# Products of ones by ones in four waits of TensorE near the end of a decoder layer

### What does this kernel compute?

```python
x = x + linear_attention(_layernorm(x))            # 16 heads, causal
x = x + cross_attention(_layernorm(x), ctx, mask)  # 77 context rows
h = _layernorm(x)
shared = _ln(silu(h @ sw1 + sb1) * (h @ sw2 + sb2)) @ sw3 + sb3    # all tokens
h_moe = h[index_b, index_t]                                       # 512 tokens
e = argmax(sigmoid(h_moe @ eg_w.T + eg_b) + exp_bias)
expert = _ln(silu(h_moe @ ew1[e] + eb1[e]) * (h_moe @ ew2[e] + eb2[e])) @ ew3[e] + eb3[e]
shared[index] = shared[index] * w_shared + expert * w_expert
x = x + shared
```

### What does the change do?

A helper issues `n` products of a 128x128 tile of ones with 512 columns of ones (bf16) into `bank[3]`, whose last reader has finished by then. It is called with 7 before the `y_products` of unit 8, with 4 before the gate products of the second expert unit, with 6 before the last `z_features` and with 3 before the last `y_products`. Nothing reads what the products write.

```diff
+            def keep_clock(pe, n):
+                pe.wait_ge(rank_read, 1)
+                for _ in range(n):
+                    pe.matmul(bank[3][:, :], ones16[:, :], ones16[:, 0:1].to_broadcast([P, 512]), start=True, stop=True)
...
                 if q == FIRST_M:
                     z_features(pe, q - 1)
+                    keep_clock(pe, 7)
                     y_products(pe, q - 1)
+                if q == FIRST_M + 1:
+                    keep_clock(pe, 4)
+                if q == NU:
+                    keep_clock(pe, 6)
                 for half in range(2):
...
                 if q == GATHERED:
                     route_ranks(pe)
+                if q == NU:
+                    keep_clock(pe, 3)
                 if q != FIRST_M:
                     y_products(pe, q - 1, expert, load_expert if q == FIRST_M - 1 else None)
```

### What did one profiled run look like?

How to read it: one execution, slowest core, us unless ns; L and a number is a source line. 1 busy time by engine, 2 the same in 40 slices (tenths; PEclk the granted TensorE clock), 3 DMA queues, 4 the chain that set the end, 5 groups by cost and what they waited for, 6 DMA issues and landing times. The chain is left out here.

```text
span 378.1 us, 10671 instructions
## 1 busy us (share of the span) xinstructions
PE 358.2 (95%) x3514; PEld 256.3 (68%) x3514; DVE 296.5 (78%) x922; ACT 163.0 (43%) x394; POOL 279.7 (74%) x414
## 2 busy tenths in 40 slices
PE   8999999999999999999999999999999999997881
PEld 4565777777777777767777777778766656654551
DVE  2588788898998899898989878887756678789572
ACT  1553453453465355445435623443456445431130
POOL 5237988776678876777876788898978889578455
PEclk9999999999999999999999999999999999999896
DMA  8993781300300120031221013004000232248650
GB/s 252 329 311 80 223 264 32 73 16 16 69 20 29 29 60 16 16 79 66 83 43 43 16 28 74 16 18 84 16 31 15 83 100 94 74 135 287 212 195 23
DMA packets 39309, 34.50 MB, mean 91 GB/s; under 512 B 4505, under 2 KB 38456, under 8 KB 39256
## 3 DMA queue, kind: packets, MB, share of 16 engines
q1 hardware_dynamic: 36392, 29.54, 27.4%
q0 software_dynamic: 1312, 3.37, 2.8%
q10 hardware_dynamic: 1552, 0.92, 0.9%
HBM read 17.55 MB, written 12.60 MB: 80 GB/s over the span
## 5 line engine op out<-in xcount | busy, mean ns | idle before, releaser
L1656 POOL TENSOR_TENSOR s_t<-s_t,causal 128x512 f32<-128x512 f32 x63 | 78.9, 1273 | 15.5 <-ACT s_t L966 15.4
L539 PE MATMUL bank<-h1t,w_qkv 128*128 128x512 f32 x112 | 52.9, 595 | 0.4 <-DVE x L1225 0.3
L1212 DVE TENSOR_TENSOR s_t<-sbank,causal 128x512 f32<-128x512 f32 x65 | 43.4, 671 | 1.1 <-PE sbank L560 1.0
L1648 POOL TENSOR_TENSOR state_wide<-state,own_pair 128x256 f32<-128x256 f32 x28 | 18.9, 676 | 25.4 <-DVE state L1203 24.3
L966 ACT ACTIVATE s_t<-sbank 128x512 f32<-128x512 f32 x63 | 33.8, 588 | 7.8 <-PE sbank L560 7.8
L560 PE MATMUL sbank<-arena 32*128 32x256 f32 x512 | 36.7, 400 | 0.0
L599 PE MATMUL bank<-s_t,vp 128*32 128x128 f32 x1024 | 34.6, 275 | 1.1 <-DVE s_t L1212 0.4
L1664 POOL TENSOR_TENSOR rr<-ve,neg_half 128x3 f32<-128x3 f32 x36 | 32.0, 889 | 3.0
L546 PE MATMUL bank<-w_qkv,h1t 128*128 128x256 f32 x128 | 34.2, 389 | 0.0
L684 PE MATMUL bank<-w_out,attn_t 128*128 128x256 f32 x128 | 33.6, 385 | 0.5 <-DVE attn_t L1293 0.5
L778 PE MATMUL sbank<-h1t,w 128*128 128x512 f32 x72 | 33.0, 597 | 0.5 <-ACT h1t L966 0.5
(11 more groups left out here) (231 smaller groups left out, 833.1 us busy)
## 6 DMA issues: line engine op xcount, KB each, us to landing
rden_t<-rden SPq DMA_DIRECT2D x64, 64.0 KB
rows<-x SPq DMA_DIRECT2D x32, 128.0 KB, 2.0
x<-in_x SPq DMA_DIRECT2D x7, 512.0 KB, 8.7
out<-x SPq DMA_DIRECT2D x7, 512.0 KB
we<-in_we SPq DMA_DIRECT2D x1, 2048.0 KB
xmask<-in_mask POOLq DMA_DIRECT2D x2, 616.0 KB, 10.3
rows<-empty SPq DMA_DIRECT2D x1, 1032.0 KB, 5.0
we<-in_we SPq DMA_DIRECT2D x1, 1024.0 KB
```

The costliest lines, as they stand in the source:

```text
L539: mm = pe.matmul(dst[:, :], w_qkv[:, ch, cb * P:(cb + 1) * P], h1t[:, g % 3, ch, :], start=(ch == 0), stop=(ch == CH - 1))
L1212: dve.tensor_tensor(s_t[:, r, :, :], sbank[r][:, :].rearrange("p (s q) -> p s q", s=4), causal[:, :].unsqueeze(1).to_broadcast([P, 4, P]), ...
L1656: pool.tensor_tensor(s_t[:, r, :, :], s_t[:, r, :, :], causal[:, :].unsqueeze(1).to_broadcast([P, 4, P]), ALU.mult)\
```

### How fast was the old version?

| what | value |
|---|---|
| time, median of 3 runs | 379.87 us (379.38 to 380.83) |
| profiled execution: own time, span | 380.09 us, 378.1 us |
| busy in the span: PE, DVE, ACT, POOL | 358.2, 296.5, 163.0, 279.7 us |
| mean granted TensorE clock over the span | 0.988 |
| TensorE's wait before the `y_products` of unit 8, L849 | 1.98 us, ended by DVE L1351 |
| before the gate products of the second expert unit, L797 | 1.05 us, ended by ACT L966 |
| before the last `z_features`, L527 | 1.56 us, ended by DVE L1401 |
| before the last `y_products`, L857 | 0.91 us, ended by ACT L1100 |
| DMA, 359.5 to 363.5 us | 305 to 391 GB/s in each half microsecond |
| eight output scatters by GpSimd, L1807 | start 363.81 to 374.80 us, about 1.3 us apart except before the fourth |

### Faster or slower?

The edit hardly moved the run time (-0.34%).

| | before | with the twenty products |
|---|---|---|
| median | 380.21 us (378.40 to 381.35, 22 runs) | 378.85 us (378.17 to 380.25, 22 runs) |
| ratio, 95% interval | | 0.9966 (0.9955 to 0.9978) |
| span of the profiled execution | 378.1 us | 377.1 us |
| mean granted clock of that execution | 0.988 | 0.998 |
| mean granted clock, all timed executions that list it | 0.982 to 0.992 (58 executions) | 0.994 to 0.998 (22 executions) |

A forecast was written before the change was run, and what follows sets the result against it. It took TensorE's path through GpSimd's scatters, beside DMA's base load and plain stores, as the bound. Of 1.1 to 1.7 us off TensorE, 0.4 to 1.0 passes: 379.87 - 0.8 = 379.1 us, range 378.2 to 380.5.

The forecast's parts named there:

- The price of a product: For each product of ones in the waits: 0.22 us at the higher clock level, half of the opening's 0.44 us.
- the rival at a slower end: In all four waits: products cost 0.44 us and overrun, ending at about 382 us; slower by over 0.5% given 0.08.
- The gain in that place: At the last dense unit's products: clock kept at 1.00 takes 1.1 to 1.7 us off TensorE's path.
- The step that missed: At the other three places: no gain, last expert products already at 1.00; about one fall's loss saved per execution.
- What was given back: At GpSimd's scatters: base load and plain stores bind, so 0.4 to 1.0 us of the 1.1 to 1.7 passes.
- The size: At the kernel's end: about 0.8 us less, 379.87 to 379.1 us.

### Why was the prediction right in direction and range, and small in size?

The prediction was that seven products of ones would keep TensorE's clock up through a 1.98 us wait, that this would take 1.1 to 1.7 us off its path, that the other places would gain nothing in the profiled execution, that DMA would let through 0.4 to 1.0 us of it, and that the kernel would go from 379.87 to 379.1 us. It measured 378.85 us beside 380.21, ratio 0.9966 (0.9955 to 0.9978).

- **The cause.** The kernel is faster because TensorE's clock no longer falls to half in the waits near the end, ahead of products that the end depends on. In the trace before, a fall made the last dense products take 3.55 us at a granted clock of 0.53; with the change they take 1.97 us at 1.00. With the change all 22 timed executions have a mean granted clock of 0.994 to 0.998; without it 58 of 58 lie at 0.992 or below. Part of that difference is the low clock behind TensorE's last product, which costs nothing, so the times are needed too: with the seven products taken out alone, the six executions of 0.995 and above had a median of 378.81 us and the six of 0.992 and below 379.91. The control is the same twenty products with one column each, which give TensorE next to no work: all 12 executions stayed at 0.992 or below and the time at 379.68 us, ratio 0.9991 (0.9975 to 1.0007). Its profiled execution happened to have no fall ahead of its last product, and its span was that of the change, 377.1 us, so nothing but the clock is needed to explain the gain.
- **The price of a product** was put at 0.22 us at the higher clock, half of the 0.44 that 14 like products take at the start of the program, and the rival at a slower end at 0.44. The half was right, though the profile lists a granted clock of 1.00 for that start too, so the rows read beforehand did not show it. In the trace six take 1.47 us with the tail of the last. In the run with the seven alone they took 1.69 us and 0.60 us of the wait was left, ended by VectorE, so the seven cost nothing. The Trainium skill, TensorE: Matmul & The Clock Gate, section Back-to-back issue gap, gives N / 2.4 + 2.5 ns as the gap of isolated products at the full clock, 216 ns for 512 columns; the trace agrees, with seven in 1.69 us where the last record alone is 0.38 long, (1.69 - 0.38) / 6 = 0.22 us.
- **The gain in that place** was right: the dense products took 1.97 us for 3.55, 1.58 us less, inside the 1.1 to 1.7 forecast. TensorE was done with them 1.78 us sooner, of which 0.20 us is that the execution was ahead before the change acts.
- **The step that missed** was that the other three places gain nothing, with one fall saved by the seven. It was read from one execution, and the place of the fall changes from one to the next. With the seven alone the kernel took 380.1 us, ratio 0.9999 (0.9981 to 1.0016): in its profile the clock held through the dense products and fell at the last transposes, and the last expert products took 2.4 us for 1.3. With the other thirteen alone it took 379.16 us, ratio 0.9986 (0.9972 to 1.0001), and half of the executions were 1.1 us slower at a lower mean clock. Without the six before the last transposes it took 379.23 us, ratio 0.9988 (0.9973 to 1.0003), and four of twelve were 1.0 us slower at a lower mean clock. The intervals of these three overlap, so what each place is worth is not settled, only that the seven alone do not give the gain of the twenty. The Trainium skill says in TensorE: Matmul & The Clock Gate, section What's actually happening, that the gate's clockwork runs freely and does not start anew with the kernel, so the point of change varies between runs of one kernel. The traces here agree for a fall in mid-kernel: before the last dense products an idle stretch of 1.98 us was followed by a fall in the kernel before, and stretches of 1.95 and 1.97 us by none in two other runs. The prediction had said that the fall may lie elsewhere in another execution and counted one loss; the likely fall of every wait should have been added up.
- **What was given back** was of the forecast kind at the first scatter. In the two profiles 1.63 us reached GpSimd's reciprocal roots, 1.07 us the first scatter and 1.0 us the end, 0.20 us of each from the earlier start. The scatter waited 0.72 us where it had waited 0.17, for the last plain stores: in four traces in which it stood idle it started 5.22 to 5.35 us after they were issued. The forecast took their time as fixed, but they were issued 0.47 us sooner than in the trace before (357.50 for 357.97 us), 0.20 us of it the earlier start; without that, less would have passed, so that the share came out is in part luck. With these stores issued ahead of the base load the idle fell back to 0.17 us and the kernel took 378.4 us, ratio 0.9949 (0.9928 to 0.9970), and the same order without any products gave 0.9970 (0.9953 to 0.9988). That the stores also held the end is not shown: the first interval meets that of the twenty products alone, and counted from the dense products of the unit before, the two traces are equally long to 0.1 us.
- **The size**: about 0.8 us was forecast, as 0.4 to 1.0 us that passes to the end, and 1.3 us came, with 0.8 to 1.7 us in the interval, so that it was small is barely clear of noise. The profiled pair lost 1.0 us, and 0.8 us without the earlier start, as forecast for one fall; the rest fits the falls in the last waits that the profiled execution before did not have, which is argued from the mean clocks and not measured by itself.

### What carries over to other kernels?

Where TensorE's clock falls in a wait, look at the mean granted clock of many executions and at every wait that could be hit, not at the one that a single profile shows: covering one place moved nothing that could be measured (0.9999, 0.9981 to 1.0016), covering all of them 0.34%. Look at where the low clock lies too, since it costs nothing behind the last product. The fillers cost 0.22 us each and fitted in the waits here; no run overfilled one. Then follow the gained time to the next wait: the plain stores standing behind a late load in the same queue held the first scatter. And before the ends of two traces are compared, compare a row from before the change acts: the traces here were up to 0.92 us apart there.

### What did the runs show of the hardware that was not expected?

- VectorE's eviction of the second-layer products of the second expert unit began 4.26 to 4.38 us after the start of GpSimd's first output scatter in seven of the eight traces (3.56 us in the other), though the last of these products had ended 0.3 to 1.1 us before, and the second block, which is all that this eviction waits for in the code, 0.8 to 1.6 us before. In those seven traces this wait moved with the first scatter, and the fourth scatter with it. TensorE's last pair before it ends at 366.16 us in the trace of the change, and VectorE starts at 367.12. It is not the six products of ones behind them (1.09 us with only the seven); no run here shows what it is.
- An idle stretch of about 2 us of TensorE is followed by a fall of the clock in some executions and not in others, in nearly the same code: 1.98 us with a fall before the change, 1.97 us without one among the one-column products.
